# An attention and FFN layer on eight cores: GpSimd idle during the first norm, its setup reordered, two scalings moved to ScalarE, four fillers in place of six

### What is the reference?

```python
def layer(x, wq, bq, wk, bk, wv, bv, wo, bo, rel_bias, W_r, W_k, W_v, mu_r, mu_k):   # x: (8, 512, 128) float32
    x = x + attention(layernorm(x), ...)     # 16 heads of 8 channels
    return x + ffn(layernorm(x), ...)

def attention(x, ...):
    q, k, v = (heads(x @ w.T + b) for w, b in ((wq, bq), (wk, bk), (wv, bv)))
    scores = q @ k.T / sqrt(8) + rel_bias[bucket_of(query - key)]      # 32 buckets, distances over 128 share one
    return (softmax(scores) @ v) @ wo.T + bo

def ffn(x, ...):
    x_prev = shift(x, 1)                     # the token before, zero for the first
    r = sigmoid((mu_r * x + (1 - mu_r) * x_prev) @ W_r.T)
    k = (mu_k * x + (1 - mu_k) * x_prev) @ W_k.T
    return r * (relu(k) ** 2 @ W_v.T)
```

### Which lines change?

GpSimd waits for the four normed blocks after its first memsets, and then zeroes the selection tile, splits the band, works out the key scales, zeroes the V tile and widens the bias of V. The scaling of Wq and of the query bias, and the copy of the key bias, are now ScalarE's. ScalarE fills the constant part of the bias table for the second pair after the stacks of the first pair, and GpSimd fills that of the last four pairs after it has split the first shift. TensorE runs four fillers in front of the transpositions.

```diff
-WARM_START, WARM_NORM, WARM_STACKS, WARM_FIRST_TILE, WARM_FFN = 8, 6, 2, 2, 13
+WARM_START, WARM_NORM, WARM_STACKS, WARM_FIRST_TILE, WARM_FFN = 8, 4, 2, 2, 13
...
             nc.scalar.activation(band_f[:, :], line_ps, ACT.Copy).then_inc(band_copied, 1)
-            act.wait_ge(near_copied, 1)
-            for p in range(ACT_FILLS):
+            act.wait_ge(wqk_loaded, 16)
+            act.wait_ge(col_loaded, 16)
+            nc.scalar.activation(w_sb[:, WQ, :], w_sb[:, WQ, :], ACT.Copy, scale=float(HD) ** -0.5
+                                 ).then_inc(wq_scaled, 1)
+            nc.scalar.activation(qk_bias[:, 0:1], col_sb[:, 0:1], ACT.Copy, scale=float(HD) ** -0.5
+                                 ).then_inc(qk_bias_ready, 1)
+            nc.scalar.activation(qk_bias[:, 1:2], col_sb[:, 1:2], ACT.Copy).then_inc(qk_bias_ready, 1)
+
+            def fill_near(p):
                 tab, near = near_columns(p)
+                act.wait_ge(near_copied, 1)
                 nc.scalar.activation(tab, near, ACT.Copy).then_inc(tab_filled, 1)
 
+            fill_near(0)
...
-            act.wait_ge(qk_bias_ready, 1)
+            act.wait_ge(qk_bias_ready, 2)
...
             stack_k(0)
             for a in range(2):
                 stack_q(0, a, slice(P, LEN))
+            fill_near(1)
             stack_k(1)
...
-            dve.wait_ge(qk_bias_ready, 1)
+            dve.wait_ge(qk_bias_ready, 2)
...
             link(nc.gpsimd.memset(ones_row[:, :], 1.0))
 
-            link(nc.gpsimd.memset(v_sb[:, :, :, :], 0.0))
-            nc.gpsimd.memset(v_sb[:, :, :, HD:HD + 1], 1.0).then_inc(v_filled, 1)
-            pool.wait_ge(col_loaded, 16)
-
-            pool.wait_ge(wqk_loaded, 16)
-            nc.gpsimd.tensor_scalar(w_sb[:, WQ, :], w_sb[:, WQ, :], float(HD) ** -0.5, None, ALU.mult
-                                    ).then_inc(wq_scaled, 1)
-            nc.gpsimd.tensor_scalar(qk_bias[:, 0:1], col_sb[:, 0:1], float(HD) ** -0.5, None, ALU.mult)
-            nc.gpsimd.tensor_copy(qk_bias[:, 1:2], col_sb[:, 1:2]).then_inc(qk_bias_ready, 1)
-
-            nc.gpsimd.tensor_copy(bv_wide[:, :], col_sb[:, 2:3].to_broadcast([P, P])).then_inc(bias_ready, 1)
-
-
+
+            pool.wait_ge(xn_ready, NB)
+            link(nc.gpsimd.memset(sel_bits[32:64, :].bitcast(F32), 0.0))
+            nc.gpsimd.memset(sel_bits[64:P, :].bitcast(F32), 0.0).then_inc(sel_zeroed, 1)
+            pool.wait_ge(sel_zeroed, 1)
             pool.wait_ge(band_copied, 1)
             for part in range(PARTS):
                 nc.gpsimd.tensor_copy(band_parts[:, part, :], band_f[:, :]).then_inc(band_split, 1)
...
-
-
-            link(nc.gpsimd.memset(sel_bits[32:64, :].bitcast(F32), 0.0))
-            nc.gpsimd.memset(sel_bits[64:P, :].bitcast(F32), 0.0).then_inc(sel_zeroed, 1)
-            pool.wait_ge(sel_zeroed, 1)
             pool.wait_ge(const_copied, 1)
...
+            link(nc.gpsimd.memset(v_sb[:, :, :, :], 0.0))
+            nc.gpsimd.memset(v_sb[:, :, :, HD:HD + 1], 1.0).then_inc(v_filled, 1)
+            pool.wait_ge(col_loaded, 16)
+            nc.gpsimd.tensor_copy(bv_wide[:, :], col_sb[:, 2:3].to_broadcast([P, P])).then_inc(bias_ready, 1)
             pool.wait_ge(near_copied, 1)
-            for p in range(ACT_FILLS, PAIRS):
-                tab, near = near_columns(p)
-                nc.gpsimd.tensor_copy(tab, near).then_inc(late_tab_filled, 1)
+            def fill_late(first, end):
+                for p in range(first, end):
+                    tab, near = near_columns(p)
+                    nc.gpsimd.tensor_copy(tab, near).then_inc(late_tab_filled, 1)
+
+            fill_late(ACT_FILLS, FIRST_HEADS)
...
             split_shift(0)
+            fill_late(FIRST_HEADS, PAIRS)
```

### Where does the old version spend its time?

The page is one execution under the profiler, slowest core; times in us unless marked ns, Lnnn a source line. Parts: engine busy times, 40 slices in busy tenths (PEclk is TensorE's granted clock), DMA queues, the critical chain, the costliest instruction groups (busy, mean ns, idle before and its releaser), DMA issues.

```text
span 91.6 us, 3095 instructions; the slowest of 8 cores (90.6 to 91.6 us)
## 1 busy us (share of the span) xinstructions
PE 83.3 (91%) x1264; PEld 48.8 (53%) x1264; DVE 70.2 (77%) x212; ACT 59.0 (64%) x92; POOL 28.5 (31%) x60
## 2 busy tenths in 40 slices
PE   5999999999999899999998999998997999999700
PEld 2243654445635344487444676453684898648600
DVE  4587098998599998989999989999557349884630
ACT  0475592466859988489895698976769840287500
POOL 7998958991071010045014110105100500000000
PEclk9999999999999999999999999999999999999985
DMA  1940585682898699354262360100100000000030
GB/s 39 191 125 5 36 162 145 56 216 42 119 142 269 91 228 260 77 50 43 79 59 45 70 52 4 26 8 5 27 9 0 7 0 7 0 0 0 0 95 23
DMA packets 8957, 6.44 MB, mean 70 GB/s; under 512 B 2829, under 2 KB 8846, under 8 KB 8942
## 3 DMA queue, kind: packets, MB, share of 16 engines
q1 hardware_dynamic: 8606, 6.03, 35.4%
q10 hardware_dynamic: 336, 0.20, 0.9%
HBM read 4.60 MB, written 1.48 MB: 66 GB/s over the span
## 4 chain that ended last, share of the span: by engine, by line
PE 62%; DVE 22%; DMA 4%; issue 3%; ACT 3%; POOL 0%; SPq 0%; DVEq 0%
DVE ps_max L1086 16%; PE ps_max L592 11%; PE ps_out L709 9%; PE ps_exp L652 6%; DMA rb_sb<-rel_bias 4%; PE ps_out L553 3%; PE ps_max L553 3%; PE ps_exp L569 3%; PE ps_exp L659 2%; PE ps_max L846 2%; PE ps_misc L709 2%; DVE maxes L1086 2%; PE ps_out L800 2%; PE ps_max L717 2%; PE ps_exp L676 2%
## 5 line engine op out<-in xcount | busy, mean ns | idle before, releaser
L1086 DVE CUSTOM_DVE_ANT_0 ps_max<-ps_max,bias_tab 128x512 f32<-128x512 f32 x64 | 42.8, 711 | 3.3 <-PE ps_max L592 2.2
L892 ACT ACTIVATE probs<-ps_exp 128x1024 f32<-128x1024 f32 x28 | 28.5, 1024 | 9.0 <-PE ps_exp L659 8.8
L592 PE MATMUL ps_max<-k_stack,q_stack 96*32 96x512 bf16 x256 | 27.4, 384 | 1.3 <-DVE maxes L1086 1.0
L652 PE MATMUL ps_exp<-q_stack,k_stack 116*32 116x512 bf16 x224 | 23.8, 381 | 0.1
L709 PE MATMUL ps_out<-probs,v_sb 128*32 128x256 f32 (+1 forms) x200 | 17.8, 405 | 0.0
L659 PE MATMUL ps_exp<-band_tab,bc_bits 96*32 96x144 bf16 (+2 forms) x224 | 17.1, 240 | 0.0
L592 PEld LDWEIGHTS ps_max<-k_stack,q_stack 96*32 96x32 bf16 x256 | 7.8, 93 | 13.7 <-DVE maxes L1086 8.8
L659 PEld LDWEIGHTS ps_exp<-band_tab,bc_bits 96*32 96x32 bf16 x224 | 8.3, 98 | 3.4
L1284 POOL CAST shift_parts<-maxes 128x8 bf16<-128x8 f32 x8 | 1.5, 189 | 26.7 <-issue 16.1
L652 PEld LDWEIGHTS ps_exp<-q_stack,k_stack 116*32 116x32 bf16 x224 | 8.3, 95 | 1.9 <-DMA q_stack<-shift_rows 0.8
L1086 DVE DVE_READ_ACCUMULATOR2_ANT maxes<- 128x1 f32 x64 | 8.9, 140 | 0.0
(11 more groups left out here) (148 smaller groups left out, 123.3 us busy)
## 6 DMA issues: line engine op xcount, KB each, us to landing
bias_tab<-bias_line_dram SPq DMA_DIRECT2D x8, 128.0 KB, 4.6
k_stack<-k_image SPq DMA_DIRECT2D x6, 96.0 KB, 2.8
q_stack<-q_image SPq DMA_DIRECT2D x12, 48.0 KB, 2.5
band_tab<-band_line_dram SPq DMA_DIRECT2D x3, 180.0 KB, 4.8
q_stack<-qconst SPq DMA_DIRECT2D x2, 144.0 KB
w_sb<-weights SPq DMA_DIRECT2D x2, 128.0 KB, 3.4
y<-y_sb SPq DMA_DIRECT2D x2, 128.0 KB, 2.3
k_image<-parts SPq DMA_DIRECT2D x1, 192.0 KB, 4.0
```

Of the source, the lines that this page charges most:

```text
L592: mm = pe.matmul(ps_max[n % 2][c * CHUNK:(c + 1) * CHUNK, :], q_stack[0:MAX_ROWS, 2 * p + a, first:first + CHUNK], k_stack[0:MAX_ROWS, p, ...
L652: pe.matmul(ps_exp[e % 2][c * CHUNK:(c + 1) * CHUNK, a, :], k_stack[0:EXP_ROWS, p, first:first + CHUNK], q_stack[0:EXP_ROWS, 2 * p + a, :] ...
L892: nc.scalar.activation(probs[g % 2][:, p % 2, :, kb, :], ps_exp[e % 2][:, :, :], ACT.Exp).then_inc(exped, 1)
L1086: nc.vector.tensor_tensor_reduce(ps_max[n % 2][:, :], ps_max[n % 2][:, :], window, 1.0, -3.0e38, ALU.add, ALU.max, maxes[p % 2][:, a, qb:q ...
```

### How long did it take before?

| | before |
|---|---|
| time, median of 3 runs | 92.76 us (92.73 to 92.96) |
| profiled execution | 93.46 us, span of the slowest core 91.6 us |
| busy share | PE 91%, DVE 77%, ACT 64%, POOL 31% |
| chain that ended last | PE 62%, DVE 22%, DMA 4%, ACT 3%, POOL 0% |
| ScalarE, second fill of the bias table ends | 8.24 us |
| ScalarE waits for the second key stack | 0.88 us, until 18.23 us |
| first tile of maxima starts on VectorE | 15.85 us |
| first exponential scores start on TensorE | 24.77 us |

### Did it help?

New time over old: 1.025, so slower.

| | before | after |
|---|---|---|
| time, median | 92.75 us (92.55 to 92.96, 4 runs) | 95.91 us (94.70 to 97.45, 4 runs) |
| ratio to before | | 1.025, 95% interval 1.017 to 1.034 |
| profiled execution | 93.46 us | 95.5 us |
| spans of the cores in it | 90.6 to 91.6 us | 90.5 to 93.7 us |
| mean granted clock of the cores in it | 0.985 to 1.000 | 0.982 (cores 1, 6, 7) to 1.000 |

The kernel became slower, and the eight cores, which ended within 1.0 us of each other, now end 3.2 us apart. (The ratio leaves out the two slowest runs of the changed kernel, 96.33 and 97.45 us, in which single cores have lower clocks as in the profiled execution; the medians of all runs are 3.4% apart.)

A forecast was written before the change was run, and what follows sets the result against it. TensorE's chain bounds the first 15 us: transpositions start 0.90 us earlier, half pace gives back 0.45, and the first key piece comes up to 0.9 sooner, counted as 0.6 us gain: 92.15 us, between 91.5 and 92.8.

The forecast's parts named there:

- Norm and GpSimd: End of VectorE's norm: last two scalings 0.60 us instead of 1.27 with GpSimd at rest; small steps add some 0.3.
- The start: TensorE's first 15 us: transpositions 0.90 us earlier, 0.45 given back if pace doubles at about 10.8; gain 0.6 us.
- ScalarE's new work: ScalarE's scalings, about 0.6 us, replace the second fill, which moves into a 0.9 us wait before the second key stack.
- The band: GpSimd's band split ends at about 12.2 us, not 9.87; reload could miss exponential scores by up to 0.5, not expected.
- What comes later: After the start: only the band split, at about 12.2 us, and its reload, possibly up to 0.5 us late, were considered.
- The way to the other side: At the start: TensorE's pace doubles only at about 14 us, some 2.6 us of work takes twice as long; 94.5 us.

### Why was the prediction wrong?

The main cause of the loss is a stop of TensorE in the middle of the kernel and the lower clock after it. The exponential scores of the third head pair need 4 KB of shift rows, the first that come by a transfer. TensorE gets there up to 1.8 us sooner than before, but the transfer does not end sooner: these scores started at 37.9 to 38.3 us before and start at 38.0 to 39.6 us after, while the first tile of maxima moved from 15.4 to 15.9 us to 13.6 to 14.4 us on seven of eight cores. TensorE's wait there grew from at most 0.3 us to between 0.5 and 2.9 us. Where the rows come when they came before, that only eats the gain: a core that started 1.84 us sooner used them at 38.03 us, before at 38.02, and ended with a span of 90.5 us, against 90.6. On three cores, which waited 2.0, 2.5 and 2.9 us, the granted clock then read 0.50 to 0.53, the 1.2 GHz level, until about 43 us on the slowest of them, and the slowest core sets the time.

The account of that core (core 1) against itself: the first tile is 1.46 us earlier (14.38 against 15.84 us) and the scores that need the rows are 1.38 us later (39.63 against 38.25 us), which together are the wait of 2.89 us. The first part costs nothing. At a clock of 0.50 for 1.4 us and 0.53 for 2.0 us, 0.70 + 0.94 = 1.64 us of work at full clock are lost. The later rows and the clock make 1.38 + 1.64 = 3.0 us, and the span grew by 2.7 us (91.0 to 93.7).

What speaks for it as the cause:

- With GpSimd splitting the band (the near part of the bias) ahead of zeroing the selection tile, the tiles started at 14.6 to 15.3 us and the band was stored 1.5 to 2.3 us sooner; TensorE waited 0.9 us at most, no core of the profiled execution fell to the half clock, and the kernel took 92.82 us, 0.995 of the kernel before.
- Within one kernel, too, the wait goes with the start. Take the profiled executions of the changed kernel, of that with six fillers put back and of that with the selection tile zeroed before the end of the norm, so that the band is stored early: the 16 cores that started the tiles at 13.6 to 14.4 us waited 1.2 to 3.1 us, the 8 that started at 15.2 to 15.8 us waited 0 to 1.2 us.
- Neither the two fillers nor the late store of the band is the loss by itself: with six fillers the ratio was 1.026, and with the band stored early but the tiles early too it was 1.022.
- With 384 KB of weights moved behind this transfer the waits were 1.5 us at most, and with fillers in the wait TensorE stayed busy although nothing came sooner. In both no core of the profiled execution fell to the half clock and the ratio was 1.012, against 1.025; these intervals (1.000 to 1.024 and 1.002 to 1.023) overlap that of the changed kernel (1.017 to 1.034), so their times alone do not show a gain over it.
- The kernel before itself took 98.5 us, with five cores at the half clock, when another order of its transfers made VectorE wait 4.5 us for a table, and TensorE 2.8 to 3.6 us behind it.

Point by point:

- Norm and GpSimd. The prediction had the last two scalings fall from 1.27 to 0.60 us with GpSimd at rest, and some 0.3 us from the small steps. Right: 0.60 us, and the norm ended 1.09 us sooner (7.63 us on core 1, 8.72 on the core profiled before). The doubled duration goes when GpSimd has nothing to do. The Trainium skill, "SBUF — State Buffer", SBUF: two separate sides, says that VectorE and GpSimd share one port pair as an exclusive lock: a VectorE operation in a two-port mode, or with two inputs in SBUF, and a GpSimd operation keep each other out for the whole instruction. The trace agrees in direction; which mode the scalings run in, no row shows.
- The start. The prediction put the gain at 0.6 us, with the fillers at half pace (0.45 us each) and the pace doubling at about 10.8 us. Of the 0.6, 0.45 was worked out and the rest added. The size depends on when the pace doubles, and that differs from core to core and from run to run: with the early doubling the tiles start at 13.6 to 14.4 us after and at 14.8 us before (seen with the other order of transfers), 0.4 to 1.2 us of gain; with the late one, which the prediction assumed, at 15.3 and 15.4 to 15.9 us, about 0.3 us. So 0.6 us lies between the two by luck; of the up to 1.8 us between the two profiles about half is gain and the rest another draw of the pace.
- ScalarE's new work. The scalings were to fit where the second fill of the bias table was, and the fill into the wait before the second key stack. Right: the scalings ran from 6.47 to 6.96 us on core 1, and the fill from 15.79 to 16.62 us, ahead of the stack at 16.77 us, which was at 18.23 us on the core profiled before.
- The band. The prediction had GpSimd end its split at about 12.2 us and the reload perhaps miss the first exponential scores by up to 0.5 us, and expected that it would not. The split ended at 12.53 us on core 1, and on five cores these scores waited 0.2 to 0.8 us for the reload. A miss, but they still started at least 0.7 us sooner than before.
- What comes later. This step failed. The prediction looked at one transfer only, the reload of the band, and took the rest of the kernel to move forward with its start. It did not ask which transfer is needed next at a fixed time. The rows for it were in the trace of before: between 34 and 36 us the DMA share of its core 7 read 1.09, at 282 GB/s, and the shift rows, issued at 36.3 us behind that, were used at 38.26 us, with a wait of 0.4 us by the weight loads of TensorE. There was no slack to give. Measured instead: a wait of up to 2.9 us for that transfer and about 1.6 us of work lost to the clock after it, 2.5% slower where 0.6 us of gain was forecast.
- The way to the other side. The prediction named a later doubling of TensorE's pace at the start, at 94.5 us. The time went beyond that, but not by this way: at the start the clock did not suffer, and what fell was the clock in the middle, after a wait for data.

The landing also depends on what stands ahead in line. On core 1, 4 KB issued at 35.04 us at the end of a busy stretch (a DMA share of 0.87 to 1.03, 229 to 239 GB/s) landed 4.54 us later, when that traffic ended. The Trainium skill, "DMA: Bandwidth & Descriptors", Queues, rings and completion order, says that each engine takes the descriptors of a ring in order, and that the signal of completion lands only after the earlier writes of that engine; the trace fits it.

What stays open: why the rows land later than before on five cores. On core 1 SyncE issued the second load of the band 3.0 us later than before (30.42 against 27.39 us) and the table just ahead of the rows 1.2 us later (34.57 against 33.36 us); with six fillers one core had the rows ready at 34.56 us and issued them only at 37.24 us. What makes the queue of SyncE late on some cores is not shown: with the band stored sooner and the tiles early the rows still landed up to 39.5 us, with the band stored sooner and the tiles later by 38.1 us. How much belongs to the second load of the band, which the same matmuls need and which the profile names as the last to land on one core with the weights moved, is open as well. And of eleven cores that waited 1.81 to 3.07 us for the rows, in the profiled executions of the same three kernels, eight fell to the half clock and three (1.81, 2.49 and 2.69 us) kept their clock; the runs do not show what decides it.

### What carries over to other kernels?

A start that is made earlier only pays as far as the next thing that does not move with it. Before counting a gain, go along the chain after the change and list each transfer that some engine waits for, with its landing and its first use; the slack of the tightest one caps the gain, and a busy DMA stretch ahead of it is a warning that it will not move. Look at the order of issue too: a transfer can be late because its queue comes to it late. A wait of TensorE of some 2 us is to be priced above its length: here eight of eleven cores fell to half the clock after waits of 1.81 to 3.07 us, on one of them worth another 1.6 us. And on eight cores the slowest one is what counts.

### What did the runs show of the hardware?

- After a wait of 1.81 to 3.07 us for the shift rows TensorE's granted clock fell to 0.50 to 0.53 on eight of eleven cores, and it was back at 1.00 some 3 to 6 us after the end of the wait. In the profiled executions the cores whose wait there was 1.75 us or less kept their clock, but for those of the next point.
- The same fall followed waits of TensorE behind VectorE of 2.8 to 3.6 us, in the kernel before as well with its transfers in another order, and one core kept its clock after 3.10 us.
- The moment at which TensorE's pace doubles after the start is not fixed: four fillers took 1.05 us on seven cores and 1.92 us on the eighth, in one execution of one kernel.
- A transfer of 4 KB took at most 1.96 us (issued at 36.30 us before, used at 38.26) and up to 4.54 us from issue to landing, with the traffic and the issues ahead of it.
